# Spectral layers of a vision tower: buffers of their own for the second turn and the squares, and another order for the mode mixing

### Which function is being tuned?

```python
h = layer_norm(x @ fc0_w + fc0_b, ln0_g, ln0_b)
h = jnp.transpose(h, (0, 3, 1, 2))
for i in range(LAYERS):                       # 4 layers
    x_ft = jnp.fft.rfft2(h)                   # only 2 x 12 x 12 modes are used
    out_ft[:, :, :12, :12] = einsum('bixy,ioxy->boxy', x_ft[:, :, :12, :12], w1)
    out_ft[:, :, -12:, :12] = einsum('bixy,ioxy->boxy', x_ft[:, :, -12:, :12], w2)
    x1 = jnp.fft.irfft2(out_ft, s=(64, 64))
    x2 = einsum('bchw,oc->bohw', h, conv_w[i]) + conv_b[i]
    h = layer_norm(x1 + x2, ln_g[i], ln_b[i])  # over the channels
    if i < LAYERS - 1: h = gelu(h)
h = gelu(h @ fc1_w + fc1_b); h = gelu(h @ fc2_w + fc2_b); h = h @ fc3_w + fc3_b
```

### What was edited?

- The second turn of h goes into xsq[:, 0], the memory that turn_x fills later in the cycle; the first stays in ht. The two turns now follow each other on VectorE.
- The second half of the squares goes into the memory of ht, the first half stays in sq. Both sums of squares now follow each other on TensorE, behind forward_y(1).
- All six half blocks of the mixing use bank 1, three in the first and three in the second cycle, each behind the copy of the one before. They stand behind forward_y(0), behind forward_y(1) and behind inverse_x(1). VectorE copies four of them, ScalarE two. The centring of the weights, done in the first pass over each layer, is divided anew.
- In a cycle with the pixel network, hidden(0) and hidden(1) take the places of forward_y(0) and forward_y(1), and variance 0 stands behind both.

```diff
+    sq_two = [sq, ht[:]...]
+    ht_two = [ht[:], xsq[:, 0]...]
...
         def mix(u, m, t, half):
...
-            if t == 1:
-                need(pe, z_done, 4 * (u - 1) + 3)
-            elif half == 0:
+            block = (2 * t + half) % 3
+            if block == 0:
                 need(pe, y_cp, 2 * u + 2)
             else:
-                need(pe, mix_v, 3 * m + t + 1)
+                need(pe, mix_v, 4 * m + (2 * t + half) // 3 * 2 + block)
...
@@ TensorE's order in a cycle @@
-            if m is not None:
-                mix(u, m, 1, 0)
-                mix(u, m, 1, 1)
             if turning:
                 forward_y(u - 1, 0)
             elif last:
                 hidden(u - 1, 0)
-            if now:
-                variance(u, 0)
+            if first is not None:
+                mix(u, first, 0, 0)
+            elif m is not None:
+                mix(u, m, 1, 1)
             if following:
                 inverse_x(u + 1, 0)
             if turning:
                 forward_y(u - 1, 1)
             elif last:
                 hidden(u - 1, 1)
             if first is not None:
-                mix(u, first, 0, 0)
+                mix(u, first, 0, 1)
             elif m is not None:
                 mix(u, m, 2, 0)
             if now:
+                variance(u, 0)
                 variance(u, 1)
             if following:
                 inverse_x(u + 1, 1)
             if first is not None:
-                mix(u, first, 0, 1)
+                mix(u, first, 1, 0)
             elif m is not None:
                 mix(u, m, 2, 1)
...
@@ VectorE @@
         def turn_h(u, ip):
...
-            need(dve, fy_mm, 2 * f + ip)
-            need(dve, m3_mm, 4 * heads(u))
-            v.transpose(ht[:].rearrange("p a b c -> p (a b c)"),
+            need(dve, fy_mm, 2 * f - 1 + ip)
+            if ip == 0:
+                need(dve, m3_mm, 4 * heads(u))
+            else:
+                need(dve, fx_mm, f)
+                need(dve, m2_mm, 2 * NSTEP * heads(u))
+            v.transpose(ht_two[ip].rearrange("p a b c -> p (a b c)"),
...
             if turning:
                 turn_h(u - 1, 0)
-            if m is not None:
-                mix_copy(m, 1)
-            if turning:
                 turn_h(u - 1, 1)
+            if first is not None:
+                if fresh(first):
+                    for i in range(4):
+                        centred(first, i)
+                mix_copy(first, 0, 0)
+            elif m is not None:
+                mix_copy(m, 1, 1)
...
@@ ScalarE @@
         def square(u, w):
...
-            need(act, var_mm, 2 * u + w)
-            s.activation(sq, h[b][:, g, :, w, :], ACT.Square).then_inc(sq_done, 1)
+            need(act, var_mm, 2 * u)
+            if u and stage(u - 1)[0] < LAYERS:
+                need(act, fy_mm, 2 * forwards(u - 1) + 1)
...
+            s.activation(sq_two[w], h[b][:, g, :, w, :], ACT.Square).then_inc(sq_done, 1)
...
-            if m is not None:
-                mix_copy(m, 1)
             if last and not turning:
                 gelu_one(u - 1, 0)
...
             if first is not None:
-                mix_copy(first, 0)
+                mix_copy(first, 1, 0)
             elif m is not None:
-                mix_copy(m, 2)
+                mix_copy(m, 2, 1)
```

More of the change, by code:

```diff
@@ L214, in tokenizer @@
     sq = xsq[:, 1].rearrange("p (a n) -> p a n", a=4)
+    sq_two = [sq, ht[:].rearrange("p a b c -> p (a b c)").rearrange("p (a n) -> p a n", a=4)]
+    ht_two = [ht[:], xsq[:, 0].rearrange("p (a b c) -> p a b c", b=2, c=C)]
     zt = sb("zturn", [P, 2, 2, 16, 32])
@@ L263, in tokenizer @@
     NSTEP = 8
-    def mix_bank(t, half):
-        return 4 + half if t == 1 else 1
     def mixed(t, half):
-        src = ps[:, mix_bank(t, half), 0:384].rearrange("p (k r c) -> p r k c", k=6, r=2)
+        src = ps[:, 1, 0:384].rearrange("p (k r c) -> p r k c", k=6, r=2)
         return ym[:, t % 2, :, 6 * half:6 * half + 6, :], src
@@ L327, in mixed_out @@
         def mixed_out(m, t):
-            need(sp, mix_v, 3 * m + t + 1)
-            need(sp, mix_a, 3 * m + t + 1)
+            need(sp, mix_v, 4 * m + t + 2)
+            need(sp, mix_a, 2 * m + t)
             sp.dma_start(scr_y[m % 2, :, :, t, :], ym[:, t % 2].rearrange("p r k c -> p r (k c)")
@@ L429, in pointwise @@
                 need(pe, m3_cp, 2 * heads(u - 1) - 1 if u else 0)
-                need(pe, mix_a, 3 * mixes(u) + (mixing(u) is not None))
+                need(pe, mix_a, 2 * mixes(u) + (mixing(u) is not None))
             else:
@@ L467, in spread @@
                 need(pe, xs_done, forwards(u))
-                need(pe, mix_a, 3 * mixes(u + 1))
                 need(pe, m2_done, NSTEP * heads(u))
@@ L499, in mix @@
                         mode = 3 * part + kk
-                        s = mm(ps[32 * q:32 * q + 32, mix_bank(t, half), 64 * mode:64 * mode + 64],
+                        s = mm(ps[32 * q:32 * q + 32, 1, 64 * mode:64 * mode + 64],
                                xm[:, 3 * q + t, :, :, ky].rearrange("p h b -> p (h b)"),
@@ L507, in forward_y @@
             need(pe, ht_done, 2 * f + ip + 1)
[L508 to L511, removed]
             for yh in range(2):
@@ L516, in forward_y @@
                                dft_y[32 * quad:32 * quad + 32, yh, :],
-                               ht[32 * quad:32 * quad + 32, :, yh, 8 * cq:8 * cq + 8].rearrange("p x c -> p c x"),
+                               ht_two[ip][32 * quad:32 * quad + 32, :, yh, 8 * cq:8 * cq + 8]
+                               .rearrange("p x c -> p c x"),
                                start=(yh == 0), stop=(yh == 1))
@@ L557, in variance @@
             for ct in range(4):
-                m = mm(ps[32 * ct:32 * ct + 32, 0, :], ones_w[:, w, :], sq[:, ct, :], start=(w == 0), stop=(w == 1))
+                m = mm(ps[32 * ct:32 * ct + 32, 0, :], ones_w[:, w, :], sq_two[w][:, ct, :], start=(w == 0), stop=(w == 1))
             m.then_inc(var_mm, 1)
@@ L566, in hidden @@
                 need(pe, z_done, 4 * u + 4)
-                m = mixing(u + 1)
-                if m is not None:
-                    need(pe, mix_v, 3 * m + 2)
-                    need(pe, mix_a, 3 * m + 2)
             else:
@@ L596, in third @@
             if j == 0:
-                need(pe, mix_a, 3 * mixes(u + 2))
+                need(pe, mix_a, 2 * mixes(u + 2))
             for ip in range(2):
@@ L716, in centred, with mix_copy @@
             v.tensor_tensor(w[:, 12:24], w[:, 12:24], mb[:, 12:24], ALU.add).then_inc(w_done, 1)
-        def mix_copy(m, t):
-            need(dve, w_mm, PIECES * m + 4 * t + 2)
+        def mix_copy(m, t, half):
+            need(dve, w_mm, PIECES * m + 4 * t + 2 * half + 2)
             need(dve, ym_out[t % 2], ym_before(m, t))
-            v.tensor_copy(*mixed(t, 0)).then_inc(mix_v, 1)
+            v.tensor_copy(*mixed(t, half)).then_inc(mix_v, 1)
         def turn_h(u, ip):
@@ L790, in _ @@
             if m is not None and fresh(m):
-                for i in range(4):
-                    centred(m, 4 + i)
+                centred(m, 6)
+                centred(m, 7)
             if turning:
                 turn_h(u - 1, 0)
-            if m is not None:
-                mix_copy(m, 1)
-            if turning:
                 turn_h(u - 1, 1)
+            if first is not None:
[5 more added lines that the diff above has]
+                mix_copy(m, 1, 1)
+                if fresh(m):
+                    centred(m, 8)
+                    centred(m, 9)
             if following:
                 turn_z(u + 1, 0)
-            if first is not None and fresh(first):
-                for i in range(4):
-                    centred(first, i)
             if turning:
                 turn_x(u - 1)
-            if m is not None and fresh(m):
-                for i in range(4):
-                    centred(m, 8 + i)
             if first is not None:
-                mix_copy(first, 0)
+                mix_copy(first, 0, 1)
+                if fresh(first):
+                    centred(first, 4)
+                    centred(first, 5)
             elif m is not None:
-                mix_copy(m, 2)
+                mix_copy(m, 2, 0)
+                if fresh(m):
+                    centred(m, 10)
+                    centred(m, 11)
             if following:
@@ L825, in _ @@
             need(pool, y_cp, 2 * u + 1)
-            need(pool, var_mm, 2 * u)
+            need(pool, var_mm, 2 * u - 1)
             need(pool, m2_mm, 2 * NSTEP * heads(u - 1) if u else 0)
@@ L845, in square @@
             need(act, y_cp, 2 * u + w + 1)
-            need(act, var_mm, 2 * u + w)
-            s.activation(sq, h[b][:, g, :, w, :], ACT.Square).then_inc(sq_done, 1)
+            need(act, var_mm, 2 * u)
+            if u and stage(u - 1)[0] < LAYERS:
+                need(act, fy_mm, 2 * forwards(u - 1) + 1)
+            else:
+                need(act, fy_mm, 2 * forwards(u - 1) if u else 0)
```

(8 more changed lines are left out.)

### Where does the old version spend its time?

One profiled execution on the slowest core, in us unless ns is written; L12 is line 12 of the kernel. 1 busy time (PEld: TensorE's weight loads), 2 busy tenths in 40 slices (PEclk: granted clock), 3 DMA queues, 4 the chain that ended last, 5 costly groups with the idle time before them and its releaser, 6 DMA issues. The chain is left out here.

```text
span 5211.8 us, 195757 instructions
## 1 busy us (share of the span) xinstructions
PE 4273.8 (82%) x92010; PEld 1935.0 (37%) x92010; DVE 2889.1 (55%) x2729; ACT 3190.5 (61%) x2511; POOL 686.5 (13%) x230
## 2 busy tenths in 40 slices
PE   6778787888888888888888888888888888888788
PEld 1344343322244444322244444322234444322466
DVE  6777767322677667321666667222667767322365
ACT  4455454778556555778555556778655556777354
POOL 1111111000111111000111111000111111000133
PEclk8778787998788888999788888899788888998677
DMA  2333323200133332200232333200142333100321
GB/s 50 117 115 114 118 83 111 67 9 7 47 112 88 98 110 81 68 10 5 60 100 83 95 107 90 66 10 7 40 115 81 101 107 92 52 7 3 94 48 27
DMA packets 372448, 364.29 MB, mean 70 GB/s; under 512 B 240830, under 2 KB 307774, under 8 KB 370238
## 3 DMA queue, kind: packets, MB, share of 16 engines
q1 hardware_dynamic: 371646, 351.78, 23.9%
HBM read 244.73 MB, written 106.95 MB: 67 GB/s over the span
## 5 line engine op out<-in xcount | busy, mean ns | idle before, releaser
L829 POOL TENSOR_TENSOR xsq<-h 128x2048 f32<-128x2048 f32 x160 | 576.3, 3602 | 4169.0 <-ACT h L841 4169.0
L841 ACT ACTIVATE h<-ps,cb 128x2048 f32<-128x2048 f32 x320 | 631.1, 1972 | 500.5 <-PE ps L456 461.3
L699 DVE TENSOR_TENSOR h<-ps,h 128x1024 f32<-128x1024 f32 x640 | 738.7, 1217 | 249.1 <-PE ps L476 249.1
L731 DVE STREAM_TRANSPOSE hturn<-h 128x2048 f32<-128x2048 f32 x256 | 590.5, 2307 | 399.1 <-issue 205.3
L853 ACT ACTIVATE h<-h,bet,gam 128x2048 f32<-128x2048 f32 x320 | 670.6, 2095 | 202.2 <-DVE h L699 202.2
L515 PE MATMUL ps<-hturn,dft_y 32*32 32x256 f32 x16384 | 631.4, 603 | 120.7 <-DVE hturn L731 81.8
L456 PEld LDWEIGHTS ps<-idft_y,zturn 28*64 28x64 f32 x32768 | 543.7, 193 | 391.0 <-issue 390.3
L456 PE MATMUL ps<-idft_y,zturn 28*64 28x64 f32 x32768 | 593.7, 297 | 75.8 <-issue 75.4
L882 ACT ACTIVATE xsq<-ps,b 128x1024 f32<-128x1024 f32 x512 | 541.9, 1110 | 43.5 <-PE ps L577 42.9
L589 PE MATMUL ps<-xsq,f 128*64 128x512 f32 x2048 | 500.4, 610 | 80.8 <-ACT hturn L892 55.8
L476 PE MATMUL ps<-rstd,selb 32*128 32x512 bf16 x1280 | 281.2, 469 | 284.9 <-DVE h L699 260.9
(11 more groups left out here) (146 smaller groups left out, 4012.6 us busy)
## 6 DMA issues: line engine op xcount, KB each, us to landing
mix_w<-scr_w SPq DMA_DIRECT2D x336, 384.0 KB, 4.4
scr_x<-xs SPq DMA_DIRECT2D x128, 288.0 KB, 3.8
xm<-scr_x SPq DMA_DIRECT2D x512, 72.0 KB, 2.2
scr_y<-ym SPq DMA_DIRECT2D x96, 384.0 KB, 6.2
yx<-scr_y SPq DMA_DIRECT2D x512, 72.0 KB
mix_w<-in_l_mix SPq DMA_DIRECT2D x48, 384.0 KB, 4.3
scr_w<-mix_w SPq DMA_DIRECT2D x48, 384.0 KB, 2.6
scr_p<-pos_s SPq DMA_DIRECT2D x8, 1024.0 KB, 3.9
```

The costliest lines, as they stand in the source:

```text
L699: v.tensor_tensor(hv, ps[:, 4 + 2 * (j % 2):6 + 2 * (j % 2), :], hv, ALU.mult).then_inc(z_done, 1)
L731: v.transpose(ht[:].rearrange("p a b c -> p (a b c)"), h[b][:, g, 2 * ip:2 * ip + 2].rearrange("p a w n -> p (a w n)")).then_inc(ht_done, 1)
L829: nc.gpsimd.tensor_tensor(sq, hv, hv, ALU.mult).then_inc(sq_half, 1)
L841: s.activation(h[b][:, g, :, w, :], ps[:, 0:4, :], ACT.Identity, bias=cb[:, k:k + 1]).then_inc(y_cp, 1)
```

### What were the times without the change?

| what | value |
|---|---|
| time, median of 3 runs (lowest to highest) | 5196.52 us (5187.31 to 5213.91) |
| profiled execution: its time / its span | 5213.62 us / 5211.8 us |
| TensorE matmul busy | 4273.8 us (82%) |
| TensorE weight load busy (overlaps) | 1935.0 us (37%) |
| VectorE busy | 2889.1 us (55%) |
| ScalarE busy | 3190.5 us (61%) |
| GpSimd busy | 686.5 us (13%) |
| from one square on GpSimd to the next, two lifting cycles | 20.50 us (1359.85 to 1380.34) |
| the same, a layer cycle without mixing | 22.52 us (1640.10 to 1662.62) |
| the same, the second mixing cycle ahead of it | 27.01 us (1613.09 to 1640.10) |
| the same, a cycle with the pixel network | 48.38 us (2240.09 to 2288.47) |

### Did it help?

Faster: a run takes 3.3% less time than it did.

The kernel took 5025.8 us (median; 5021.4 to 5031.9) against 5200.1 us: a ratio of 0.967 with an interval of 0.9655 to 0.9686. The profiled execution has a span of 5024.7 us, 187 us less than the one of before, so it shows somewhat more than the medians do.

A forecast was written before the change was run, and what follows sets the result against it. The prediction took TensorE to bound the layer cycles, losing short waits for VectorE. Its terms, 125 us gained less 26 us lost, made about 100 us off 5196.5 us, so 5097 us, between 5035 and 5165 us.

The forecast's parts named there:

- the mixing 32 us net: Mixing pairs: 48 us gained over 32 pairs, less 16 us for waiting on the landing of xm.
- 1.42 us of waits: Plain layer cycle: TensorE's waits of 0.66 us (second turn), 0.60 us (turn_x) and 0.16 us (statistics) would go.
- 39 forecast for 56: Plain layer cycles: 39 us gained over 56 cycles, with the next pointwise 0.7 us earlier in each.
- the 0.7 us: Plain layer cycle: next pointwise estimated only 0.7 us earlier, its statistics hanging on inverse_x(1), turn_z and their durations.
- 1.6 us each: Lifting cycles: 1.6 us gained of 2.14 us of waits, over 24 cycles 38 us.
- the 1.5 us: Mixing pairs: 1.5 us gained for each of 32 pairs, from the copy's wait and shorter first-cycle waits; 48 us.
- the 1.14 us: Second mixing cycle: forward_y(0) waits 1.14 us for the copy of two half blocks ahead; this wait would go.
- The landing of xm: First mixing cycle: first half block comes some 4 us earlier, near xm's landing; costs 0.5 us for each of 32, 16 us.
- The rival of 4 us in each first mixing cycle: xm lands 4 us too late, holding TensorE; costs 128 us over 32 cycles, 5225 us; chance of slower 0.06.
- A loss of 10 us: Pixel network's 32 cycles: variance 0 no longer fills the wait for the first gelu, costing 10 us.
- the 0.3 us each: Pixel network's cycles: estimated loss of 0.3 us in each of 32, as variance 0 leaves the first gelu's wait.

### Why was the prediction right in direction and too small?

The measured gain of 171 us has two main causes of about the same size: the buffers of their own for turn and squares with the two sums in a row (91 us by the ratio of 0.9825, with the mixing left as it was: 5097.0 against 5191.2 us), and the new order of the mixing's half blocks with their copies (86 us alone, 5103.9 us; 80 us on top of the buffers). The prediction named both mechanisms, gave the mixing 32 us net and misjudged three sizes: the plain cycles, the mixing pairs and the pixel network's cycles. (In a cycle the two forward_y feed forward_x, VectorE's turn_h and turn_x come ahead of them, the sums are those of the squares for the statistics, spread begins a cycle's forward transform, hidden is the pixel network's first matmul, and a pair is the two cycles in which a batch is mixed.)

- **Plain layer cycles: right in mechanism, half in size.** The prediction counted 1.42 us of waits, and held that the next pointwise would come only 0.7 us earlier. It came 1.35 us earlier: 18.78 us behind the start of spread before, 17.43 us after, and the mean cycle is shorter by 1.36 us, over 52 cycles 71 us against 39 forecast for 56. The step that failed is the 0.7 us, taken from inverse_x(1), turn_z "and their durations". What it named is right: after the change VectorE waits 0.38 us for inverse_x(1) ahead of turn_z. But forward_y(1), behind which turn_x and turn_z stand, begins 1.84 us earlier (12.35 us behind the start of spread before, 10.51 after), and little of that is lost again. How the 0.7 us were worked out is not on record. A chain of durations set end to end would come out too long by half a microsecond, as groups of matmuls begin before the modelled end of the group ahead: from forward_y(0) to forward_x the durations sum to 8.53 us (2.31 + 0.93 + 2.31 + 1.06 + 1.04 + 0.88), and their starts lie 8.01 us apart.
- **What the two buffers did there.** With the turn's buffer alone the cycle went from 22.92 to 22.38 us, as forward_x still waited 56.4 us in the whole kernel for turn_x; with the sums moved behind forward_y(1) to 21.82 us, and that wait fell to 6.3 us. The prediction credited the turn's buffer with all the waits. The sums' new place is the second half of it: inverse_x alone now stands between the two forward_y, so turn_x starts earlier and the sums fill its time.
- **Lifting cycles: right.** 1.6 us each was forecast, 2.04 us came (20.64 to 18.60 us). Of the 1.41 us ahead of forward_x 0.58 us stay in the cycle shown, and TensorE's wait for the last step of the statistics grew (5.6 to 15.1 us in all), so their chain holds the period, as the prediction had said.
- **Mixing pairs: the largest miss.** Forecast were 1.5 us for each of 32 pairs less 0.5 us of waiting for xm; the pairs in the layers gave 2.39 us each over 21, and 9.8 us each over 3 with centring. With the four pairs in the lifting and the four in the pixel network all 32 gave 101 us, where 32 net were forecast. The failed step is the 1.5 us, made of the wait for a copy, which goes, while "the matmuls only change places". That wait was over-sized: the 1.14 us of the one cycle read is the longest of 24 such waits, which average 0.71 us. The place was worth more. In the 21 pairs forward_y waited 25.6 us in all for the turn before and 0.8 us after. The mixing alone, with one buffer for the turn, brings this to 1.9 us, since the half block behind forward_y(0) covers the second turn. With the whole change the mixing's own wait for the copy of the half block before went there too (8.1 us to none). The sum also had no term for the centring. In the three pairs in the layers with centring that copy's wait went from 17.0 to 2.2 us, while forward_y's wait for the turn rose from 2.0 to 14.7 us; the rest of their 29 us was not taken apart.
- **A term that the prediction did not have: waits without a releaser.** TensorE's waits for which the profile shows no releaser came to 111 us before, 133 us with the buffers and sums alone, 78 us with the mixing alone and 87 us after, so between 32 and 46 us of what the mixing brought stands in them, in one profiled execution of each kernel. One such wait of 1.65 us stands inside a forward_y(1) of the kernel with the old mixing. Why the new order has fewer of them was not tried; what they wait for stands in the last section.
- **The landing of xm: right in kind, smaller.** 16 us were forecast; TensorE waited 9.7 us for it in all, 1.3 us at most, 0.46 us for each of the 21 pairs in the layers, where all of it lies. The rival of 4 us in each first mixing cycle did not come.
- **Cycles with the pixel network: the right sign, far too small.** A loss of 10 us was forecast for 32 cycles, because the sum no longer fills the wait for the first gelu. It was 1.36 us a cycle without mixing (48.76 to 50.12 us), 26 us over 19 of them, and with that one sum put back there the kernel took 4987.4 us and not 5025.8, some 0.6% less by the ratios. The failed step is the 0.3 us each, taken as a longer wait: TensorE's idle time in these cycles was 7.94 us before, 8.01 us after and 7.98 us with the sum put back, as other waits shrank by what the wait for the gelu grew. What grew is the busy time, 40.82, 42.11 and 40.90 us, with the same matmuls at a lower clock. In one cycle the stretch behind hidden(0) had a granted clock of 0.76 after and of 1.00 with the sum put back, and in these hidden(1) took 1.90 and 1.14 us and the sum 1.94 and 1.06 us. Of TensorE's two levels, 1.2 and 2.4 GHz, the latter is 1.00. Hidden(1) took over 1.4 us in 13 of the 19 cycles after, in one before and in none with the sum put back. By what way the sum's place moves the clock stays open: hidden(0), ahead of the wait, was slow in the first stretch too (1.88 against 1.14 us). The Trainium skill, page "TensorE: Matmul & The Clock Gate", Part 1, section "What's actually happening", says that "the default state is throttled, and activity releases the throttle"; these two stretches of 7 us do not decide it, as the one at 0.76 holds 44 matmuls and 1.45 us of idle time and the one at 1.00 holds 56 and 2.11 us.

Not settled: how much of the mixing's 80 to 86 us belongs to the one bank, to the places and to the redivided centring was not tried one by one; the times by kind of cycle separate only the pairs with centring, 29 us over three of them.

### What carries over to other kernels?

When a wait sits in a chain, estimate the new chain from the starts of groups in the trace and not from their durations set end to end. Read a wait in all its cycles before it is priced; the 1.14 us that the prediction read was the longest of 24. Work that is not urgent belongs where its engine would otherwise wait for another, one piece at each such place, and a block that is moved should be followed in every kind of cycle: the same sum that was worth taking out of the layer cycles was worth leaving in the network's. A buffer shared by two halves is best judged with what follows the second half, since freeing it alone may only move the next wait.

### What was not expected of the hardware?

- Taking a short group of matmuls out of a wait left TensorE's idle time as it was (7.94 and 8.01 us a cycle) and slowed the groups around it: eight matmuls of hidden took 1.14 us in a stretch with a granted clock of 1.00 and 1.90 us in one with 0.76. Put back, it gave back 1.24 us a cycle. A short filler in a wait can pay for itself.
- TensorE's waits without a releaser go with instruction loads. In a second mixing cycle of the kernel with the old mixing, forward_y(1) was interrupted for 1.65 us with no releaser in the profile, and the clock behind it was lower (the next sum took 1.96 us). The page of the profile counts 725 instruction loads with 11.88 MB, so 16 KB each, and one of them had landed 1.43 us before that wait ended. In the six kernels' traces, behind their first 100 us, 621 of 628 such waits end 1.1 to 1.7 us after the landing of such a load, of TensorE's other waits about a tenth. So they wait for instructions, as far as times can show it; no run changed the loads. The Trainium skill, page "Runtime: NRT & Kernel Launch", section "Instruction fetch mechanics", says that an engine's instructions are refilled in 16 KiB blocks and that the cost is mostly hidden. The size agrees, and 78 to 133 us of these kernels were not hidden.
